# Score products of the row two ahead placed between the transposes of the current row, in a four-layer attention and expert kernel

**Profiler page.** The page is one execution under the profiler, slowest core; times in us unless marked ns, Lnnn a source line. Parts: engine busy times, 40 slices in busy tenths (PEclk is TensorE's granted clock), DMA queues, the critical chain, the costliest instruction groups (busy, mean ns, idle before and its releaser), DMA issues. The chain is left out here.

```text
span 995.3 us, 21795 instructions; the slowest of 8 cores (980.4 to 995.3 us)
## 1 busy us (share of the span) xinstructions
PE 851.4 (86%) x8034; PEld 704.8 (71%) x8034; DVE 730.3 (73%) x1572; ACT 601.2 (60%) x1280; POOL 281.0 (28%) x568
## 2 busy tenths in 40 slices
PE   3876887699999998978997989999999987756995
PEld 3453556588888887957886458888888876545885
DVE  4333896589999995856676449899999959564994
ACT  2333675589999995333102249899999932435992
POOL 2600000123333331027400013455554425000551
PEclk9878997899999997989998979999999979876997
DMA  4002156914434320010004878788888310124650
GB/s 118 1 0 50 43 169 190 247 58 108 107 107 107 108 55 1 2 53 1 1 1 133 241 223 235 211 245 245 247 250 243 112 51 1 43 80 142 175 147 11
DMA packets 75818, 113.53 MB, mean 114 GB/s; under 512 B 11140, under 2 KB 53024, under 8 KB 75712
## 3 DMA queue, kind: packets, MB, share of 16 engines
q1 hardware_dynamic: 74672, 111.08, 39.6%
q10 hardware_dynamic: 1040, 1.05, 0.4%
HBM read 92.28 MB, written 18.26 MB: 111 GB/s over the span
## 5 line engine op out<-in xcount | busy, mean ns | idle before, releaser
L1174 DVE CUSTOM_DVE_ANT_0 L0a_prob<-L0a_s_ps,L_bias,NS 128x512 f32<-128x512 f32 (+7 forms) x128 | 101.9, 806 | 19.7 <-DMA L_bias<-table 10.2
L1118 PE MATMUL L0a_t_ps<-ident,L0a_prob 128*128 128x128 f32 x576 | 110.2, 288 | 3.6 <-ACT L0a_prob L1216 0.9
L1174 DVE CUSTOM_DVE_ANT_0 L2a_prob<-L2a_s_ps,L_bias,NS 128x512 f32<-128x512 f32 (+7 forms) x128 | 102.9, 806 | 13.5 <-PE L2a_s_ps L1106 8.9
L1118 PE MATMUL L2a_t_ps<-ident,L2a_prob 128*128 128x128 f32 x576 | 109.4, 286 | 3.4 <-ACT L2a_prob L1216 0.9
L1183 DVE SCALAR_TENSOR_TENSOR L0a_pT_lo<-L0a_t_ps,L0a_pT_hi 128x512 f16<-128x512 f32 x144 | 97.5, 689 | 12.9 <-ACT L0a_pT_hi L1225 12.6
L1183 DVE SCALAR_TENSOR_TENSOR L2a_pT_lo<-L2a_t_ps,L2a_pT_hi 128x512 f16<-128x512 f32 x144 | 96.1, 688 | 11.0 <-ACT L2a_pT_hi L1225 10.6
L1216 ACT ACTIVATE L2a_prob<-L2a_prob,L2a_ext 128x512 f32<-128x512 f32 (+7 forms) x128 | 98.9, 775 | 7.7 <-DVE L2a_ext L1174 7.4
L1216 ACT ACTIVATE L0a_prob<-L0a_prob,L0a_ext 128x512 f32<-128x512 f32 (+7 forms) x128 | 98.9, 775 | 6.7 <-DVE L0a_ext L1174 6.6
L1225 ACT ACTIVATE L0a_pT_hi<-L0a_t_ps 128x512 f16<-128x512 f32 x144 | 83.4, 590 | 24.3 <-PE L0a_t_ps L1118 22.5
L1225 ACT ACTIVATE L2a_pT_hi<-L2a_t_ps 128x512 f16<-128x512 f32 x144 | 83.3, 590 | 13.5 <-PE L2a_t_ps L1118 11.9
L1104 PE MATMUL L0a_s_ps<-K,L_first_q 128*128 128x512 f32 x192 | 77.7, 405 | 13.3 <-DMA L_first_q<-qT 9.1
(11 more groups left out here) (464 smaller groups left out, 2533.9 us busy)
## 6 DMA issues: line engine op xcount, KB each, us to landing
L_bias<-table SPq DMA_DIRECT2D x32, 512.0 KB, 5.6
L_first_q<-qT SPq DMA_DIRECT2D x28, 512.0 KB, 4.9
qT<-O SPq DMA_DIRECT2D x10, 1024.0 KB, 5.1
L_bias<-in_fside_16xSxS SPq DMA_DIRECT2D x16, 512.0 KB, 7.6
L_first_q<-qT SPq DMA_DIRECT2D x28, 256.0 KB, 6.1
L_bias<-in_fside_16xSxS SPq DMA_DIRECT2D x16, 448.0 KB, 6.7
qT<-O SPq DMA_DIRECT2D x28, 256.0 KB, 3.9
L_bias<-in_fside_16xSxS SPq DMA_DIRECT2D x16, 384.0 KB, 9.0
```

The lines of the kernel that those rows point to most:

```text
L1118: last = pe.transpose(t_ps[bank][:, j * P:(j + 1) * P], prob[u % 2][:, s * P:(s + 1) * P], ident[:, :])
L1174: v.tensor_tensor_reduce(out=prob[par][:, at:at + n], in0=s_ps[p % 2][:, 0:n], in1=src, scale=1.0 if cosine else -1.0, scalar=NS[:, u, r:r ...
```

**Starting point.**

| what | value |
|---|---|
| median of 3 runs | 1003.33 us (993.49 to 1032.09) |
| profiled execution, slowest core | 995.3 us span |
| spans of the 8 cores | 980.4 to 995.3 us |
| TensorE, VectorE, ScalarE busy, whole span | 86%, 73%, 60% |
| L0 attention (162 to 377 us): TensorE, VectorE, ScalarE busy | 200.37, 185.30, 184.47 of 215.00 us |
| L2 attention (587 to 799 us): the same | 205.68, 190.04, 190.10 of 212.00 us |
| L3 attention (893 to 969 us): the same | 66.65, 58.29, 59.62 of 76.00 us |
| granted TensorE clock in these three | 0.96, 0.98, 0.89 of full speed |

**Task.**

```python
xn = layernorm(x, g_in)
q = (xn @ Wq).reshape(b, n, H, DH).transpose(0, 2, 1, 3) * scale     # L0, L3: q, k l2-normed, scaled by 8
k, v = split(xn @ Wkv); k = concat([null_k, k]); v = concat([null_v, v])
sim = jnp.einsum('bhid,bjd->bhij', q, k) + concat([null_col, attn_bias])
sim = jnp.where(causal_mask, neg, sim)
sim = jnp.where(mask_p[:, None, None, :], sim, neg)
attn = jax.nn.softmax(sim, axis=-1)
out = jnp.einsum('bhij,bjd->bhid', attn, v)
return layernorm(out.transpose(0, 2, 1, 3).reshape(b, n, INNER) @ Wo, g_out)
```

**Patch.** The products of a row become single calls (`score(u, p, i)`). At each place TensorE issues the first product of row p + 2, then waits for the exponential of row p; after each transpose of row p it issues products up to a quota, `1 + (s - start[p] + 1) * ceil((others - 1) / n)`, where n is the number of transposes of the row and others that of the products; what is left follows the last transpose. A fourth transpose that completes a group signals before the product behind it, and the value products of that step come after it. The number of instructions, their operands and the other engines' programs stay as they are.

```diff
+            def score(u, p, i):
+                b, r = u % 2, order[p]
+                n = key_tiles[r] * P
+                if i == 0:
+                    if p == 0:
+                        wait(pe, q_in[b], u // 2 * 32)
+                    wait(pe, row_added, count(u, RQ, p - 1))
+                c, second = i // 2 * ONE_BANK, i % 2
+                w = min(ONE_BANK, n - c)
+                keys = (S - n if cosine else 0) + c
+                q, K = ((q1, K1), (q2, K2))[second]
+                last = pe.matmul(s_ps[p % 2][:, c:c + w], q[b][:, r * P:(r + 1) * P], K[:, keys:keys + w],
+                                 start=not second, stop=bool(second))
+                if i == products_of(p) - 1:
+                    last.then_inc(scored, 1)
+
+            def products_of(p):
+                return 2 * -(-key_tiles[order[p]] * P // ONE_BANK)
+
             def scores(u, p):
-                b, r = u % 2, order[p]
-                if p == 0:
-                    wait(pe, q_in[b], u // 2 * 32)
-                wait(pe, row_added, count(u, RQ, p - 1))
-                n = key_tiles[r] * P
-                keys = S - n if cosine else 0
-                for c in range(0, n, ONE_BANK):
-                    w = min(ONE_BANK, n - c)
-                    pe.matmul(s_ps[p % 2][:, c:c + w], q1[b][:, r * P:(r + 1) * P],
-                              K1[:, keys + c:keys + c + w], start=True, stop=False)
-                    last = pe.matmul(s_ps[p % 2][:, c:c + w], q2[b][:, r * P:(r + 1) * P],
-                                     K2[:, keys + c:keys + c + w], start=False, stop=True)
-                last.then_inc(scored, 1)
-
-            def turn(u, p):
+                for i in range(products_of(p)):
+                    score(u, p, i)
+
+            def turn(u, p, left):
+                n, made = start[p + 1] - start[p], 0
+                others = products_of((p + 2) % RQ) if left > 2 else 0
+                if others:
+                    score(*ahead(u, p, 2), 0)
+                    made = 1
                 wait(pe, exp_done, count(u, RQ, p + 1))
                 for s in range(start[p], start[p + 1]):
                     g, j = divmod(s, 4)
...
                     last = pe.transpose(t_ps[bank][:, j * P:(j + 1) * P], prob[u % 2][:, s * P:(s + 1) * P], ident[:, :])
                     if j == 3:
                         last.then_inc(turned, 1)
+                    due = others if s == start[p + 1] - 1 else min(others, 1 + (s - start[p] + 1) * -(-(others - 1) // n))
+                    while made < due:
+                        score(*ahead(u, p, 2), made)
+                        made += 1
+                    if j == 3:
                         if g >= LAG:
                             weigh(u, g - LAG)
...
             def step(u, p, left):
-                if left > 2:
-                    scores(*ahead(u, p, 2))
-                turn(u, p)
+                turn(u, p, left)
```

**Predicted.** It took TensorE as nearly full (busy 205.7 of 212.0 us in the third layer's stage). 1.5 us per head gave 48 us, plus 5 for the last attention, less 13 credited: 1003 + 40 = 1043 us, range 1008 to 1062.

**Effect.** New time over old: 1.080, so slower.

The changed kernel took 1079.1 us (median of 4 runs, 1074.7 to 1081.0) against 1001.5 us (now the median of 4): 1.080 times the time before, 95% interval 1.074 to 1.085. It is slower, on the side that was forecast, by 78 us and not 40.

The account below looks back on a forecast made before the run.

Parts of the forecast that it names:

- the side that was forecast: Whole kernel: slower by over 2%, given a chance of 0.77.
- No saving in mixing products with transposes, and no cost either: On TensorE: a 512-column product costs 0.24 us and a further transpose about 0.10, with no saving seen in mixing them.
- At the first place (the 7-tile row's transposes) the products end 1.0 us behind the wait's end, and the add of the 8-tile row starts 1.2 us later than before: Before row 3: three products move behind the exponential's wait, ending 1.0 us after 688.24; VectorE's add starts near 689.5.
- The transposes of the 8-tile row slip by 1.0 us: Row 5's transposes: they end a chain of product, add, exponential without slack, so they start 1.0 us later.
- the chain that the prediction gave no slack: Row 5: product, add (1.28 us), exponential (1.14 us), transposes, said to have no slack.
- TensorE's idle time grows by 0.7 + 0.8 = 1.5 us per head, and that is the loss: TensorE, two waits per head: 0.7 us more idle before row 3, 0.8 before row 5; 48 us over two layers.
- Other places are free, or gain from earlier transposes: Away from the two places: transposes start earlier and feed ScalarE sooner; with slack, credited with 13 us.
- The 13 us that the prediction credited for earlier transposes: Credit for transposes that start earlier elsewhere and feed ScalarE sooner, together with slack: 13 us.
- Both layers lose alike: First and third attention: the same 1.5 us per head, for 16 heads in two layers, 48 us.
- The last attention loses 5 us: Last attention, with its other rows: a rough 5 us added to the loss.

**Why the prediction had the cause right and the size wrong.**

The main cause: at two places of each head TensorE waits for ScalarE's exponential, and the score products that had filled that wait now stand behind it, mixed with transposes and value products. VectorE needs the last of them for its next add, and that add stands in its order ahead of the splits and of all later adds. From the start of the 7-tile row's transposes to the add of the 6-tile row it took 3.06 us before and 6.00 after, 2.94 us more, and a head of the third layer grew by 2.98 us (12.79 to 15.77). With the old order put back at just these two places the kernel took 1007.0 us, 1.4% above the kernel before; with the new order at just these two it took 1062.0 us, 6.8% above; the whole change costs 8.0%.

Point by point:

- *No saving in mixing products with transposes, and no cost either.* Held. Between transposes, a product and a transpose follow each other at 0.35 us (764.87 to 765.22), near the 0.24 + 0.10 us of before. With no transpose between products, all but the first of them in one group behind the wait, 3.9% was still lost; and with the new order everywhere but at the two places only 1.4% was. So it is not TensorE's time for the alternation that costs.
- *At the first place (the 7-tile row's transposes) the products end 1.0 us behind the wait's end, and the add of the 8-tile row starts 1.2 us later than before.* Right in kind, too small. The last product was issued 1.18 us after the first transpose, and the add started 1.80 us after it; before it started 0.04 us after, so it came 1.76 us later. The prediction left out twelve value products (0.36 us), which stand there because the place's first transpose completes a group of four. The same holds at the second place. With these value products held back at the two places both of VectorE's waits shrank by 0.4 us and the kernel took 1057.7 us and not 1079.1 (6.4% above the kernel before and not 8.0).
- *The transposes of the 8-tile row slip by 1.0 us.* They slipped by 1.47 us (764.04 to 768.47 is 4.43 us, against 2.96); the value products are most of the rest. That is less than the 1.76 us of the add, since ScalarE began the exponential 0.36 us after the add's end before (689.56 to 689.92) and 0.04 us after it now: of the chain that the prediction gave no slack, 0.3 us was slack.
- *TensorE's idle time grows by 0.7 + 0.8 = 1.5 us per head, and that is the loss.* This step failed; a head lost 2.98 us. The two waits for exponentials were sized well in sum: at the weight loads they are 0.98 and 1.09 us against 0.56 and 0.26 before, 1.25 us more (0.42 at the first place, where 0.7 was put, and 0.83 at the second). But the sum stopped there. It put at nothing TensorE's waits for VectorE, which grew by more: 1.11 us per head for splits, where there was none, and 0.70 us for adds that free a score buffer. It took the slip of the first place and subtracted products that had only moved, and it did not follow the chain one link further: the 6-tile row's products stand behind the second wait too, and its add started 1.57 us after that wait's end and not 0.10, another 1.47 us. The loss is plainest on VectorE. It had 11.9 us of work in a head of 12.8 us, and every add that comes late holds up all behind it. Its idle time grew from 0.91 to 4.05 us per head, while its work stayed.
- *Other places are free, or gain from earlier transposes.* This failed too, in a small way: with the new order everywhere but at the two places a head is 13.34 us, 0.55 above before, since VectorE now waits 0.45 and 0.37 us for products at places 7 and 1. The 13 us that the prediction credited for earlier transposes are not there.
- *Both layers lose alike.* The third layer lost 47.8 us and the first 30.9. In the first layer a head grew less, from 12.8 to 15.3 us, which makes 40 us; why less than in the third was not followed up. The kernel before also lost time there once, at the third head, waiting for loads: VectorE 10.2 us for a bias, TensorE 9.1 us for queries on its slowest core, VectorE 6.8 to 12.0 us over the eight. With slower heads the loads come in time: on the slowest core after, neither wait is there, and on no core is it over 1.9 us. By these numbers that took some 9 us off the loss, which the prediction did not see.
- *The last attention loses 5 us.* It lost 1.8 us.

The Trainium skill, Perfetto Trace Analysis, "Identifying the Most-Contended Engine", says that TensorE's matmul busy share is no good measure of how near the engine is to its limit. The trace agrees: by its matmuls TensorE was busy 97% of the third layer's attention before, by its weight loads 85% (179.87 of 212.00 us), and VectorE 90%; and the same 576 transposes there count as 109.4 us of busy time before and 132.7 after, with mean durations of 286 and 289 ns. The Trainium skill, TensorE: Matmul & The Clock Gate, Part 2, states that matmuls stay in program order and only weight loads are pulled ahead; the trace agrees, in that the products written behind a transpose that waited (764.04) were issued behind it (764.12 and later).

What stays open: what the 0.64 and 0.47 us per head that TensorE waits for VectorE's splits after the change are worth by themselves. When the value products at those places were issued one group later, the time did not change (1075.8 us), but the first wait went to the next transpose and the second to the value products of the next group, so neither was priced alone.

**What to carry to other kernels.**

Work that fills a wait is worth its place ahead of that wait; before a product is moved behind one, ask which engine waits for its result and what stands behind that engine's next instruction. To price such a move, do not count only the waits that it touches: follow the chain from engine to engine until it closes (here product, add, exponential, transpose, next product, next add), and check the growth on an engine whose work stays the same and whose records overlap little, here VectorE. And list everything that the new order puts between the wait and the last piece that someone needs, down to work that a group's end happens to trigger there.

**What was not expected of the hardware.**

In the changed kernel with value products held back, at every place, until the place's score products were issued (1050.6 us), the slowest core's granted clock was 0.81 of full speed for a while in the third layer (684 to 716 us), that is, between the two levels of 1.2 and 2.4 GHz, and a head took 15.79 us there (699.78 to 715.57). With the clock back at 1.00 (731 to 746 us) it took 14.6 us (730.62 to 745.23). At a clock lower by a fifth a head was only 8% longer: the part of the chain that lies on VectorE and ScalarE does not follow TensorE's clock (the add of 1024 columns took 1.28 us and its exponential 1.15 us at both).
